# Two banks for scores and five for the other work, in place of three and four

**Profiler page.** One profiled execution on the slowest core, in us unless ns is written; L12 is line 12 of the kernel. 1 busy time (PEld: TensorE's weight loads), 2 busy tenths in 40 slices (PEclk: granted clock), 3 DMA queues, 4 the chain that ended last, 5 costly groups with the idle time before them and its releaser, 6 DMA issues.

```text
span 4820.2 us, 86442 instructions
## 1 busy us (share of the span) xinstructions
PE 4618.8 (96%) x23417; PEld 2584.5 (54%) x23417; DVE 3299.7 (68%) x5735; ACT 2415.6 (50%) x4967; POOL 3511.1 (73%) x1556
## 2 busy tenths in 40 slices
PE   6999999999999999999999999999999999999987
PEld 3445555555555555555555555555555555555544
DVE  4667777677777767676677667676777676767753
ACT  1555445454454545445455454544545455454552
POOL 0887777777776777677777777776777777777782
PEclk8999999999999999999999999999999999999998
DMA  3221121211212122121211222112121221212100
GB/s 93 61 69 47 28 77 46 68 43 41 73 37 74 36 70 53 34 67 43 75 47 28 68 56 67 43 41 74 36 73 37 68 51 36 69 47 63 34 20 21
DMA packets 118582, 254.67 MB, mean 53 GB/s; under 512 B 35376, under 2 KB 39984, under 8 KB 118064
## 3 DMA queue, kind: packets, MB, share of 16 engines
q1 hardware_dynamic: 118064, 248.58, 19.2%
HBM read 70.72 MB, written 25.17 MB: 20 GB/s over the span
## 4 chain that ended last, share of the span: by engine, by line
PE 80%; DVE 8%; issue 6%; ACT 3%; SPq 1%; POOL 1%; DMA 0%; ACTq 0%; DVEq 0%; POOLq 0%
PE bank L466 13%; PE bank L675 13%; PE bank L690 12%; PE bank L473 11%; PE bank L479 6%; PE bank L624 5%; PE bank L602 5%; PE bank L630 4%; DVE mx L932 3%; PE bank L635 2%; DVE simm L1098 2%; PE bank L580 2%; PE bank L642 1%; DVE rden L1118 1%; ACT prob L847 1%
## 5 line engine op out<-in xcount | busy, mean ns | idle before, releaser
L1234 POOL TENSOR_TENSOR psums<-psums,prob 128x1024 f32<-128x1024 f32 x1152 | 2715.9, 2382 | 376.9 <-ACT prob L847 369.1
L932 DVE TENSOR_REDUCE mx<-bank 128x1 f32<-128x512 f32 x3072 | 1984.0, 676 | 672.8 <-PE bank L466 630.9
L847 ACT ACTIVATE prob<-bank 128x512 f32<-128x512 f32 x3072 | 1617.6, 603 | 563.9 <-PE bank L675 484.7
L466 PE MATMUL bank<-ks,qs 96*128 96x512 f32 x3072 | 1376.8, 450 | 25.9 <-DVE mx L932 19.8
L675 PE MATMUL bank<-qs,ks 98*128 98x512 f32 x3072 | 1366.5, 446 | 35.8 <-ACT prob L847 28.2
L1234 POOL TENSOR_TENSOR psums<-prob 128x1024 f32<-128x1024 f32 x192 | 454.2, 2386 | 759.5 <-PE bank L580 675.1
L690 PE MATMUL bank<-prob,vt 128*32 128x512 f32 x6144 | 826.9, 610 | 1.2 <-ACT prob L847 1.2
L466 PEld LDWEIGHTS bank<-ks,qs 96*128 96x128 f32 x3072 | 591.2, 193 | 377.9 <-DVE mx L932 130.0
L675 PEld LDWEIGHTS bank<-qs,ks 98*128 98x128 f32 x3072 | 586.5, 191 | 332.4 <-issue 106.6
L473 PE MATMUL bank<-xn,wqkv 128*128 128x512 f32 x1152 | 552.4, 617 | 4.6 <-ACT xn L735 3.9
L1118 DVE RECIPROCAL rden<-rden 128x128 f32<-128x128 f32 x384 | 361.6, 943 | 22.1 <-ACT rden L781 21.1
(11 more groups left out here) (114 smaller groups left out, 3499.2 us busy)
## 6 DMA issues: line engine op xcount, KB each, us to landing
ks<-kst SPq DMA_DIRECT2D x576, 128.0 KB, 2.3
qs<-qst SPq DMA_DIRECT2D x1152, 64.0 KB, 2.0
xc<-x SPq DMA_DIRECT2D x75, 512.0 KB, 3.5
xr<-x SPq DMA_DIRECT2D x51, 512.0 KB, 4.5
y<-xr SPq DMA_DIRECT2D x48, 512.0 KB, 3.5
qs<-nmp SPq DMA_DIRECT2D x192, 8.0 KB, 1.9
wqkv<-qkv_t SPq DMA_DIRECT2D x1, 1728.0 KB, 10.1
wproj<-proj_t SPq DMA_DIRECT2D x1, 576.0 KB, 11.1
```

Source lines behind the costliest of these rows:

```text
L466: return mm(out, qs[0:96, half_buf, h, qt * P:qt * P + P], ks[0:96, buf, h, kh * 512:kh * 512 + 512], start=True, stop=True)
L847: nc.scalar.activation(prob[:, (2 * S + h // 2) % 6, (h % 2) * 512:(h % 2) * 512 + 512], score[(4 * S + h) % 3][:, :], ACT.Exp, scale=SCAL ...
L932: return v.tensor_reduce(mx[:, half, i, m % 2:m % 2 + 1], out[:, :], AX.X, ALU.max)
L1234: nc.gpsimd.tensor_tensor(psums[:, p, :], so_far, prob[:, (2 * S + p) % 6, :], ALU.add).then_inc(sum_done, 1)
```

**Starting point.**

| what | before |
|---|---|
| time, median of 3 runs | 4805.89 us (4803.31 to 4809.3) |
| the profiled execution | time 4821.96 us, span 4820.2 us, mean granted clock 0.98 |
| TensorE matmuls | busy 4618.8 us, 96% of the span |
| VectorE | busy 3299.7 us, 68% |
| ScalarE | busy 2415.6 us, 50% |
| GpSimd | busy 3511.1 us, 73% |
| score matmuls (L675) | 3072, mean 446 ns |
| exponentials (L847) | 3072, mean 603 ns |
| max tiles (L466), and their reductions (L932) | 3072 each, mean 450 ns and 676 ns |

**Task.**

```python
def _L0_conv_ref(x, qkv_w, proj_w, proj_b):
    ...
    qkv = jnp.einsum('bnc,oc->bno', xt, qkv_w)
    ...
    attn = jnp.einsum('bhnd,bhmd->bhnm', q, k) * SCALE
    attn = jax.nn.softmax(attn, axis=-1)
    out = jnp.einsum('bhnm,bhmd->bhnd', attn, v)
    ...
    out = jnp.einsum('bnc,oc->bno', out, proj_w) + proj_b

def _L1_conv_ref(x, Wf, bf, Wv, bv, Wp, bp, sim_alpha, sim_beta):
    v = jnp.einsum('bchw,dc->bdhw', x, Wv) + bv[None, :, None, None]
    f = jnp.einsum('bchw,dc->bdhw', x, Wf) + bf[None, :, None, None]
    ...
    sim = jax.nn.sigmoid(sim_beta + sim_alpha * jnp.einsum('bmc,bnc->bmn', cen_n, tok_n))
    idx = jnp.argmax(sim, axis=1)
    ...
    agg = (jnp.einsum('bmn,bnc->bmc', sim, v2) + vc) / (sim.sum(-1, keepdims=True) + 1.0)
    out = jnp.einsum('bmn,bmc->bnc', sim, agg)
    ...
    out = jnp.einsum('bdhw,od->bohw', out, Wp) + bp[None, :, None, None]

x = x + _L0_conv_ref(_gn(x), ...)
x = x + _L1_conv_ref(_gn(x), ...)
```

**Modification.** The eight banks are dealt out anew: two for scores, five in the ring of work banks, one for the output. Score n now waits for the exponential of score n - 2 instead of n - 3, and item i of the other work for the reader of item i - 5 instead of i - 4. The order of instructions on every engine, and what they compute, stay the same.

```diff
--- before.py
+++ after.py
@@ -22,7 +22,7 @@
 NORM_EPS2 = 1e-24
 FOURS, FW = 4, C // 4
 KROWS = 98
-RING = 4
+RING = 5
 
 
 C_ID, C_GA, C_BD, C_MD, C_SEL, C_W16, C_ONE, C_NH = 0, 128, 224, 320, 344, 856, 888, 920
@@ -301,7 +301,7 @@
         rs = sb("rs", [P, 1])
 
         bank = [ctx.enter_context(nc.psum_tensor(f"bank{i}", [P, 512], f32))[:, :] for i in range(8)]
-        score, work, obank = bank[0:3], bank[3:7], bank[7]
+        score, work, obank = bank[0:2], bank[2:7], bank[7]
 
 
         const_in = sem("const_in")
@@ -671,8 +671,8 @@
                     half, kb = divmod(s, 8)
                     if kb == 0 and h == 0:
                         pe.wait_ge(nm_in, win.count(6 * 32, 32 * (2 * g + half + 1)))
-                    pe.wait_ge(exp_done, win.count(192, 4 * S + h - 2))
-                    mm(score[(4 * S + h) % 3][:, :], ks[0:KROWS, win.ks(g), h, kb * P:kb * P + P],
+                    pe.wait_ge(exp_done, win.count(192, 4 * S + h - 1))
+                    mm(score[(4 * S + h) % 2][:, :], ks[0:KROWS, win.ks(g), h, kb * P:kb * P + P],
                        qs[0:KROWS, (2 * g + half) % 3, h, :], start=True, stop=True).then_inc(score_ready, 1)
 
                 def weighted_values(S):
@@ -845,7 +845,7 @@
                     act.wait_ge(pv_done, win.count(48, S - 2))
                     act.wait_ge(sum_done, win.count(84, sums(R + 1 if R % 8 == 0 else R, h // 2)))
                     nc.scalar.activation(prob[:, (2 * S + h // 2) % 6, (h % 2) * 512:(h % 2) * 512 + 512],
-                                         score[(4 * S + h) % 3][:, :], ACT.Exp, scale=SCALE0).then_inc(exp_done, 1)
+                                         score[(4 * S + h) % 2][:, :], ACT.Exp, scale=SCALE0).then_inc(exp_done, 1)
 
                 def heads_out(S):
                     H = (S // 8 - 1) % 6
```

**Outcome.** New time over old: 1.0415, so slower.

The changed kernel takes 5004.07 us (median of 4 runs, 4999.76 to 5017.38) against 4807.6 us: ratio 1.0415, 95% interval 1.0402 to 1.0427.

The account below looks back on a forecast made before the run. The prediction took TensorE, busy for 96% of the span, to bound the kernel. It summed 4806 + 380 (score delays) - 30 (fifth work bank) = 5156 us and predicted 5155 us, range 5070 to 5215.

Parts of the forecast that it names:

- who waits for whom: In each attention step, score 2 waits for the first exponential, loading at 2609.47 instead of 2608.94; score 3 for the second.
- 0.50 us for each step: Delay of score 3 and everything behind it in TensorE's order, over about 757 steps: a cost of 380 us.
- a merged row of four exponentials: First exponential of a step, begun at 2608.82: taken to last 2.06/4 = 0.515 us and end at 2609.34.
- paid almost in full: Any delay of TensorE in a step of attention, 768 such steps, was said to lengthen the kernel almost by its size.
- its strongest way to be wrong: Unseen TensorE slack, half a microsecond per step after the weighted values, absorbs the delay: about 4790 us; chance of faster 0.03.
- the small worth of the fifth work bank: Five work banks shorten TensorE's waits for evictions and give back little: a gain taken as 30 us.
- the waits for the max reductions: TensorE's waits for the evictions ahead of the max tiles, 19.8 us, cited for the fifth bank's gain.

**Why the prediction was right in its cause and wrong in its size.**

**The main cause of the slower time.** With two score banks, score 2 of a step needs the bank whose exponential has only just begun, and TensorE, which the kernel is bound by, loses 0.2 us or more in 638 of the 768 steps. With the two score banks alone (four work banks, one bank empty) the kernel took 5038 us against 4804 us on the same chip; the score matmuls 0 to 3 took 285 us more over 768 steps, and as much (291 us) in the changed kernel. The granted clock was 0.98 in both, so it is not the clock. When 1.06 us of other matmuls were put between score 1 and score 2, the two and five banks took 4793 us, 47 us less than three and four banks in the same order, and from score 0 to score 3 only 21 us more. So the cost comes of two banks with score 2 at this place in the order, and not of a ScalarE that is too slow as a whole.

**Right: who waits for whom.** The prediction said that the change makes TensorE wait for ScalarE within each step. It read that score 2 would load its weights when the first exponential is over, 0.53 us later than before. Over all steps the median distance of the weight loads of scores 1 and 2 went from 0.471 to 0.996 us, by 0.525 us.

**Wrong: 0.50 us for each step; it was 0.38.** The prediction took 757 steps at 0.50 us, 380 us. This term failed, because a delay of a weight load was priced as a delay of the matmul. Weights are loaded ahead, while the matmul before still runs. Score 2 before, and score 2 in the changed kernel:

```profile
2608.94 0.19 PEld L675 LDWEIGHTS bank<-qs,ks 98*128 98x128 f32 x1
2609.18 0.40 PE L675 MATMUL bank<-qs,ks 98*128 98x512 f32 x1
...
2613.59 0.19 PEld L675 LDWEIGHTS bank<-qs,ks 98*128 98x128 f32 x1 [0.68 <-ACT prob L847]
2613.59 0.50 PE L675 MATMUL bank<-qs,ks 98*128 98x512 f32 x1 [0.24 <-ACT prob L847]
```

Before, score 2's weights were loaded at 2608.94 and its matmul began at 2609.18 and ended by the record at 2609.58, 0.64 us after the load began. After the stall the row of the matmul starts with the load and lasts 0.50 us. So 0.14 us of the 0.525 us were the lead of the load, which is lost without cost. From score 1 to score 3 the loads moved by 0.49 us (median 0.997 to 1.484), the matmuls by 0.40 us (0.939 to 1.343). In 130 steps less than 0.2 us was lost; in them score 3 had already come late before (0.73 us behind score 2 in the median, 0.47 us in the others). So the sum is 291 us and not 380 us, which accounts for 89 us of the miss, some 76 us by the 0.10 us in each of 757 steps and the rest by the steps that lost less.

The prediction also divided a merged row of four exponentials, 2.06 us, by four. Two of them make 1.09 us and one lasts 0.60 us, so they start 0.49 us apart and overlap: the first one ended at 2609.42, not at 2609.34. Here it did no harm, since the load of score 3 at 2609.47 had been read directly.

The Trainium skill, "TensorE: Matmul & The Clock Gate", section "Step-by-step: what each phase is for", says that the next tile's weights load while this tile's matmul runs. These rows agree: a lead of 0.24 us ahead of score 2 before, and none when the bank came free late.

**Missed: some 70 us that the stall itself gave back.** The prediction said that what delays TensorE in a step is paid almost in full, and put the old waits that a delay could swallow at nothing in its sum. It named slack behind the scores as its strongest way to be wrong, half a microsecond in each step. There is none in most steps. But a few steps held waits of TensorE for VectorE. With four work banks kept and only the score banks cut to two, the time from score 3 to the next score 0 fell by 70 us in all in the traces. By the medians it is 51 us on one chip (5038 less 4804 is 234 us, where 285 us were lost between scores 0 and 3) and 77 us on another (5035 less 4826 is 209 us, 286 us lost), so the size is known to some 20 us only.

The cause shows in five of the 48 steps of a window. Behind their scores TensorE waits for VectorE anyway, and a later TensorE waits less. Four of them take as long in all as before (4.67 and 4.67 us, 5.60 and 5.60, 9.64 and 9.56, 7.26 and 7.25), so that the stall is swallowed whole, and the fifth takes 7.97 in place of 8.16 us, because weights that had sat idle for 0.96 to 1.04 us behind VectorE no longer do. These five give about 36 us over the 14 full windows. Whether the rest is of the change stays open: in five of the 14 full windows of the traced execution before a VectorE operation of 128 x 256 had run beside GpSimd additions for 3.4 us in place of 1.07 us and held an eviction back, so that TensorE was idle for 2.45 us and then ran at half its granted clock (16 us in all), and six times it ran at half clock in another step (10 us), where the other kernel did so in other steps.

**Right: the small worth of the fifth work bank.** 30 us were forecast, and 30 us measured, 5038.08 less 5008.58 us on one chip. Nearly all of it is one step of each window, in which the matmuls of layer 1 waited for the evictions at line 1089: in all steps such waits are 41.4 us before, 26.9 us with two score and four work banks, none with five. The estimate had been built on the waits for the max reductions (19.8 us, then 10.9 us), the wrong row, so its size was partly luck.

**The sum.** In terms of the score starts: +291 (forecast +380), -70 for what the stall gave back (forecast 0), -35 for the fifth bank (forecast -30), together +186 us against a forecast of +350 us; the medians say +196 us. Both large errors pointed the same way, and the range of 5070 to 5215 us left no room for the two together.

**What to carry to other kernels.**

When a buffer is taken from one ring and given to another, price both in the order of issue. In one step of the kernel before, score 0's matmul began at 2608.15, its exponential ran from 2608.82 to 2609.42, and its bank could be used at 2609.47, 1.32 us after the matmul began. The order asks for the weights of the score two further on at 2608.94, after 0.79 us, so with two banks it waits 0.53 us; with three banks the score that needs this bank is the next one, whose weights were loaded at 2609.47 just as it came free. So the third bank was worth 234 us (5038 less 4804) and the fifth work bank 30 us. Price a stall at the matmul and not at its weight load, and subtract the lead of the load; then look for old waits behind it that the delay will swallow. And before buying a bank, look for work that can stand in the gap: with the weighted values moved there, two and five banks took 47 us less than three and four.

The Trainium skill, "Perfetto Trace Analysis", section "Matmuls", says that independent matmul groups should rotate through different PSUM banks so that one's evacuation overlaps the next one's matmuls. The runs agree (with two banks in place of three for the scores the time rose by 234 us), and add that what a bank is worth depends on the distance in TensorE's order too: 30 us for the fifth work bank.

**What the runs showed of the hardware.**

A VectorE operation with both inputs in SBUF is held up by GpSimd until a GpSimd instruction ends. In the kernel before, the 64 comparisons at line 1098 have one shape and one length of work:

```profile
L1098 DVE TENSOR_TENSOR simm<-ch_a,least x64: 424/1006/6373, 459.0 to 4802.1; 128x256 f32<-128x256 f32 x64
```

0.42 us at the least, 1.01 us in the median, 6.37 us at the most. The four that ran beside no GpSimd instruction took 0.42 to 0.43 us. Each of the 60 others took 0.68 us or more and ended 0.28 to 0.29 us after a GpSimd instruction ended, and so did all that ran beside one in the six other traces (304 in all). One of them began at 1708.37 and took 3.42 us: GpSimd's additions ran from 1706.81 to 1709.20 and from 1709.12 to 1711.50, so the comparison was kept out over the end of one addition and the whole of the next. Others that began at the same place beside such a pair were done 0.28 us after the first, in 1.07 us; what decides which is not shown.

The Trainium skill, "SBUF — State Buffer", section "🔬 SBUF: two separate sides", describes the port pair shared by VectorE and GpSimd as an exclusive lock that is held for a whole instruction, and counts VectorE operations with two SBUF inputs among those that take it, against a GpSimd operation that reads SBUF. The trace agrees: with a shared bandwidth the ends would not lie 0.28 us behind the end of a GpSimd instruction in 60 of 60 cases.

TensorE's granted clock can fall to half (1.2 GHz) within a kernel that keeps TensorE busy for 96% of the span. In the kernel before it did so in five windows behind an idle time of 2.45 us: in the one looked at, six matmuls took 2.93 us at a granted clock of 0.50, where the six of the same shape before the idle time had taken 1.46 us at 1.00.
